# Twenty-four transposes of the identity ahead of B's, and ScalarE's copy of B's table moved ahead of its split of A, in a multi-adapter LoRA kernel

## The edit

TensorE transposes the identity 24 times into the first bank of `t_bank` as soon as the identity is made, before it waits for B; the results are overwritten. ScalarE's two copies of B's table come ahead of its three copies for the split of A instead of behind them. Nothing else differs.

```diff
--- before.py
+++ after.py
@@ -31,6 +31,7 @@
     A_BY_DVE = (0, 2, 4, 6)
     B_HOME, A_HOME, PARTS_HOME = TILES - 1, TILES - 2, TILES - 6
     B_OWN = CHUNKS * RANK
+    WARM_UPS = 24
 
     rows = x.rearrange("s t d -> (s t) d").rearrange("(n p) d -> p n d", p=P)
     out_rows = out.rearrange("s t d -> (s t) d").rearrange("(n p) d -> p n d", p=P)
@@ -185,6 +186,8 @@
         @block.tensor
         def _(pe):
             pe.wait_ge(ident_steps, 2)
+            for _ in range(WARM_UPS):
+                nc.tensor.transpose(t_bank[0][:, 0:P], ident[:, :], ident[:, :])
 
             pe.wait_ge(b_loaded, 16)
             for unit in range(B_UNITS):
@@ -279,18 +282,18 @@
             act.dma_start(b_nat, b_in.rearrange("a r i -> (a r) i")).then_inc(b_loaded, 16)
             act.dma_start(id_row[:, :], ids.rearrange("(o s) -> o s", o=1)).then_inc(ids_loaded, 16)
 
-            act.wait_ge(a_loaded, 16)
-            for h in range(HALVES):
-                nc.scalar.copy(a_rounded(h, 1, 0), a_nat[:, :, h, :, :]).then_inc(a_high_act, 1)
-            act.wait_ge(a_rest_dve, 1)
-            nc.scalar.copy(a_rounded(0, 1, 1), a_part(0, 0, 1)).then_inc(a_rest_act, 1)
-
             for unit in range(B_UNITS):
                 act.wait_ge(t_filled, unit + 1)
                 nc.scalar.copy(
                     b_table[:, :].rearrange("p (a c r) -> p c a r", a=ADAPTERS, c=CHUNKS)
                     [:, unit * HALF:(unit + 1) * HALF],
                     t_bank[unit][:, :].rearrange("p (c a r) -> p c a r", c=HALF, a=ADAPTERS)).then_inc(t_copied, 1)
+
+            act.wait_ge(a_loaded, 16)
+            for h in range(HALVES):
+                nc.scalar.copy(a_rounded(h, 1, 0), a_nat[:, :, h, :, :]).then_inc(a_high_act, 1)
+            act.wait_ge(a_rest_dve, 1)
+            nc.scalar.copy(a_rounded(0, 1, 1), a_part(0, 0, 1)).then_inc(a_rest_act, 1)
 
             def copy_x(duo, unit):
                 tile, half = unit // 2, unit % 2
```

## The computation

```python
B_sel = B[adapter_ids]                        # (64, 16, 1024)
A_sel = A[adapter_ids]                        # (64, 1024, 16)
Bx = jnp.einsum('bni,bri->bnr', x, B_sel)
out = jnp.einsum('bnr,bor->bno', Bx, A_sel)
return x + out * SCALING
```

## Baseline

| what | value |
|---|---|
| median of 3 runs | 99.81 us (99.6 to 101.11) |
| the profiled execution | 99.22 us, span 97.3 us |
| mean granted TensorE clock | 0.971 of full |
| busy: PE, GpSimd, VectorE, ScalarE | 78.8, 66.9, 58.4, 53.7 us |
| moved by DMA | 34.83 MB, mean 358 GB/s |
| first gather of the A table on GpSimd | 17.56 us |
| GpSimd's last gathers and doubling end | 90.90 us |

### Profiler output for the unedited kernel

How to read it: one execution, slowest core, us unless ns; L and a number is a source line. 1 busy time by engine, 2 the same in 40 slices (tenths; PEclk the granted TensorE clock), 3 DMA queues, 4 the chain that set the end, 5 groups by cost and what they waited for, 6 DMA issues and landing times.

```text
span 97.3 us, 3676 instructions
## 1 busy us (share of the span) xinstructions
PE 78.8 (81%) x1448; PEld 61.7 (63%) x1448; DVE 58.4 (60%) x105; ACT 53.7 (55%) x138; POOL 66.9 (69%) x152
## 2 busy tenths in 40 slices
PE   0070999995999999999989999999999999824620
PEld 0060999883687877878757758787876878522300
DVE  0027055030587695969684839677695959587970
ACT  1328548894476757476666737676747567430000
POOL 6000550729739898999889797979798989989100
PEclk9999999999999999999999999999999999999855
DMA  1999999999999999999999999999997666555596
GB/s 25 312 323 406 409 412 414 407 404 417 404 409 407 409 402 411 414 397 411 419 406 414 411 412 424 407 412 412 411 372 320 259 269 247 221 222 215 215 392 254
DMA packets 11202, 34.83 MB, mean 358 GB/s; under 512 B 2866, under 2 KB 2866, under 8 KB 11186
## 3 DMA queue, kind: packets, MB, share of 16 engines
q1 hardware_dynamic: 11040, 34.08, 88.7%
q10 hardware_dynamic: 146, 0.52, 1.6%
HBM read 17.83 MB, written 16.78 MB: 355 GB/s over the span
## 4 chain that ended last, share of the span: by engine, by line
PE 74%; DMA 6%; POOL 5%; issue 5%; DVE 4%; ACT 1%; POOLq 1%
PE t_bank L218 35%; PE bx_bank L231 19%; PE y_banks L251 17%; DMA x_all<-in_A 6%; PE y_banks L209 5%; POOL a_duo L161 4%; DVE x_all L360 3%; DVE x_all L335 1%; ACT x_all L286 1%; DVE x_all L338 1%; ACT b_table L290 1%; POOL b_duo L150 0%; POOLq L42 0%; POOL bx_parts L168 0%; POOLq L161 0%
## 5 line engine op out<-in xcount | busy, mean ns | idle before, releaser
L360 DVE TENSOR_TENSOR x_all<-y_banks,x_all 128x1024 f32<-128x1024 f32 x32 | 39.2, 1224 | 19.1 <-PE y_banks L251 18.5
L298 ACT COPY x_t<-t_bank 128x512 f32<-128x512 f32 x64 | 34.6, 590 | 21.2 <-PE t_bank L218 21.1
L161 POOL CAST a_duo<-a_table 128x512 fp32r x64 | 36.7, 616 | 4.3 <-ACT a_table L303 4.0
L218 PE MATMUL t_bank<-ident,x_all 128*128 128x128 f32 x256 | 35.9, 284 | 3.0 <-ACT b_table L290 2.4
L218 PEld LDWEIGHTS t_bank<-ident,x_all 128*128 128x128 f32 x256 | 28.2, 143 | 9.8 <-issue 8.3
L150 POOL COPY b_duo<-b_table 128x256 f32 x64 | 22.9, 400 | 13.0 <-ACT b_table L290 8.3
L251 PE MATMUL y_banks<-a_duo,bx_parts 64*128 64x512 f32 x128 | 20.4, 427 | 4.4 <-POOL bx_parts L168 2.3
L231 PE MATMUL bx_bank<-x_t,b_duo 128*32 128x64 f32 x1024 | 21.2, 222 | 1.7 <-issue 1.3
L231 PEld LDWEIGHTS bx_bank<-x_t,b_duo 128*32 128x32 f32 x1024 | 15.8, 109 | 6.0 <-issue 5.0
L251 PEld LDWEIGHTS y_banks<-a_duo,bx_parts 64*128 64x128 f32 x128 | 11.6, 188 | 9.6 <-issue 5.2
L352 DVE TENSOR_TENSOR bx_parts<-bx_bank,bx_parts 32x64 fp32r<-32x64 f32 x64 | 14.1, 220 | 4.8 <-ACT bx_parts L313 3.7
(11 more groups left out here) (11 smaller groups left out, 5.3 us busy)
## 6 DMA issues: line engine op xcount, KB each, us to landing
out_y<-x_all SPq DMA_DIRECT2D x32, 512.0 KB, 7.3
x_all<-in_x SPq DMA_DIRECT2D x15, 1024.0 KB, 19.5
x_all<-in_x SPq DMA_DIRECT2D x2, 512.0 KB, 6.6
x_all<-in_B ACTq DMA_DIRECT2D x1, 512.0 KB, 4.3
x_all<-in_A SPq DMA_DIRECT2D x1, 512.0 KB, 6.0
id_row<-in_ids ACTq DMA_DIRECT2D x1, 0.2 KB
```

Of the source, the lines that this page charges most:

```text
L161: last = nc.gpsimd.tensor_copy(a_duo[duo % 2][:, k, :], a_table[:, bass.ds(adapters[k] * BANK, BANK)])
L218: last = nc.tensor.transpose(t_bank[unit % 2][:, c * P:(c + 1) * P], x_all[:, 2 * duo + tile, at:at + P], ident[:, :])
L298: nc.scalar.copy(x_t[duo % 2][:, half * HALF:(half + 1) * HALF, tile, :], t_bank[unit % 2][:, :].rearrange("p (c n) -> p c n", c=HALF)).th ...
L360: nc.vector.tensor_tensor(here, y_banks[tile][:, :], here, ALU.add).then_inc(y_drained, 1)
```

## Expected

The prediction took TensorE as the chain in the first 18 us, where the tables are made. An earlier start of A's units (1.7 us) plus faster first 16 (0.9) made 2.6 us, some perhaps lost: 97.3 us, range 96.4 to 98.7.

## Measured

Change in run time: -3.2%.

The changed kernel takes 96.29 us (median of 10 runs, 95.63 to 96.97) against 100.28 us for the kernel before in the same runs (98.86 to 101.11): ratio 0.968, 95% interval 0.9635 to 0.973, faster. Medians are of all runs, while the ratio leaves out runs more than 1.5% above the fastest of their kernel, so it differs from the quotient of the medians, 0.960.

What follows compares the result with a forecast made beforehand.

Steps and rivals of the forecast that it cites:

- the same two terms: Start of the kernel, making the tables: A's units start 1.7 us earlier, and their first 16 take 0.9 us less.
- Both mechanisms of the prediction: Table making: ScalarE copies B's table earlier, so TensorE waits less; the 24 warm-ups bring TensorE to its fast pace sooner.
- The warm-ups end near 6.3 us, and B's transposes near 7.3.: TensorE's start: 24 warm-ups from 1.47 take about 4.9 us; B's eight, now fast, end no earlier than before.
- ScalarE is done with A's split at 9.6, and A's units start at 9.7.: ScalarE copies B's table at 6.8 to 7.9, then A's three copies; A's units start 1.7 us earlier.
- fit in between: The first tile's transposes on TensorE fit in while ScalarE does its copies, before A's units start at 9.7.
- the forecast path: ScalarE copies B's table, then does A's three copies until 9.6; A's units on TensorE start at 9.7.
- A's first 16 take 1.9 us instead of 2.85.: A's first 16 units on TensorE, if it stays fast: 0.9 us more gain.
- Some may be lost in ScalarE's queue.: Part of the 2.6 us may be lost, since ScalarE now takes the first tile's copies after A's; no size given.
- What comes earlier there comes earlier at the end.: Time gained in the first 18 us should reach the kernel's end, since DMA has slack in the last quarter.
- The strongest way to no gain: All 24 warm-ups slow, B's transposes wait until 7.3, A's units start near 10.7, slow: gain under 1 us, time 99.2.

## Review

### Why the prediction was right

The forecast was 97.3 us (96.4 to 98.7) from 99.81, a gain of 2.5 us, with a chance of 0.64 for faster by over 2%. The measured ratio of 0.968 makes 96.6 us of 99.81, a gain of 3.2; the medians were 96.29, just under the range, and 100.28. The main cause is that TensorE gets through the making of the tables sooner: GpSimd's first gather of A, which every later duo follows, starts at 14.68 us instead of 17.56. That is 2.88 us, and the prediction had 2.6, in the same two terms: A's first transposes start 1.96 us earlier (9.34 instead of 11.30; the forecast 1.7 counts from 11.3 to 11.5), and the first 16 of them take 0.91 us less (forecast 0.9).

Both mechanisms of the prediction are there, and each was tried alone. With the new order of ScalarE's copies alone the kernel took 98.07 us (ratio 0.985), with the 24 warm-ups alone 97.10 and 97.46 us on two chips (0.969 and 0.981), with both 96.05 us on the second chip (0.970) and 96.29 us at first (0.968). The gather of A started at 15.99 us with the order alone, 16.08 and 15.99 with the warm-ups alone, 14.68 and 14.77 with both. So the order gives TensorE an earlier start (the first tile at 8.21 instead of 9.57) and 1.57 us at the gather, the warm-ups make it fast from B's transposes on and give 1.48 to 1.57, and together they give 2.79 to 2.88, nearly the sum.

Point by point:

- *The warm-ups end near 6.3 us, and B's transposes near 7.3.* In the first trace they ended sooner. The 24 took 4.27 us from 1.52, where 4.9 had been estimated, and B's eight ended at 6.67 instead of 7.12, though they began 0.45 later. In the second trace with both parts the 24 took 4.69 and B's eight ended at 7.09, no earlier than before, as forecast; the warm-ups were then on the chain that ended last.
- *ScalarE is done with A's split at 9.6, and A's units start at 9.7.* They started at 9.34, and in that trace it was not ScalarE (done at 8.90) that held them. TensorE waited 1.60 us for the first tile of x, which landed at 8.22, and A's units followed its eight transposes. The prediction had these "fit in between"; they were the path. In the second trace the forecast path held: ScalarE ended its split at 9.31, TensorE waited 0.24 us for it, and A's units started at 9.42. The two paths nearly tie. The prediction had not priced the load of x, and that it came so near the start of A's units is partly luck.
- *A's first 16 take 1.9 us instead of 2.85.* They took 1.94.
- *Some may be lost in ScalarE's queue.* In the first trace nothing was: it copied the first tile from 8.96, and TensorE did not wait for it. In the second it was the 0.24 us.
- *What comes earlier there comes earlier at the end.* It does, and more: GpSimd's last doubling came 3.89 us earlier. The extra 1.0 was not forecast. From the first gather of A to the last doubling it took 72.94 and 73.00 us in two traces of the kernel before, 72.28 with the order alone, 72.58 and 71.49 with the warm-ups alone, 71.93 and 71.90 with both. In this stretch TensorE's pauses with no semaphore to wait for add up to 1.9, 2.0, 1.3, 2.0, 0.8, 1.2 and 1.3 us, and without them 70.6 to 71.0 is left in all seven. (The pause ahead of the very last multiplication by B, 0.11 and 0.46 us with both parts, isn't counted, since TensorE waited for GpSimd right behind it.) So these pauses account for most of the difference. The longest, 1.28 and 1.32 us in the kernel before, ended 1.41 and 1.35 us after a packet of instructions had landed; in the changed kernel that packet landed in time. But with the warm-ups alone the pauses came to 2.0 us in one trace and 0.8 in the other, so how much of the 1.0 the change gives every time isn't known.
- The tail gives 0.5 back: the last adds start 1.26 us behind the last multiplications instead of 0.77, at a granted clock of 0.50 instead of 0.64. An unchanged run of the kernel before had 1.26 too, so this comes with the run and not with the change.

The strongest way to no gain, all warm-ups slow, did not occur: about 14 of 24 ran slow, as TensorE's stretches in the changed kernel show (start and end, length, busy, number of matmuls that touch the stretch, granted clock, DMA share, GB/s):

```profile
1.50:3.50 2.00, 1.98 (x10) 1.00 0.70 198
3.50:4.50 1.00, 1.00 (x6) 1.00 1.02 323
4.50:5.60 1.10, 1.10 (x12) 1.00 1.23 277
```

In the last stretch twice as many fit into nearly the same time as in the one before it. The column's 1.00 means nothing ahead of 4.51 us, where the trace's clock records begin.

### What to carry to other kernels

Read idle time at the start twice: as a wait that an order of copies can shorten, and as time in which TensorE could be working up to its fast pace, since a slow first stretch on the path costs as much as a wait. Put the work that frees a buffer for the engine on the path ahead of work that is only wanted later, even if both are ready. Before pricing such a gain, look for what comes next in line, here the load of x's first tile at 8.22 us: it bounds how much earlier anything behind it can start. And where a trace puts a pause down to nothing, lay the DMA's packets of instructions beside it before you credit its going to the change.

### What the hardware showed

TensorE's slow start doesn't show in the granted-clock column, which says 1.00 from the first slice on, while eight transposes take 1.94 us and later 1.04. It does show in the trace's clock records, from which the column is made: they begin with a grant of 1.00, the level of 2.4 GHz, at 13.22 us in the kernel before and at 4.51 us in the changed one, and ahead of the first record the column has nothing to go by. Right there the transposes go from 421 to 273 ns each, and from 0.213 us apart to 0.109; in the other five traces the first record (from 4.64 to 15.39 us) falls together with that step too. No record gives the level ahead of it, but the doubled spacing is that of 1.2 GHz. The Trainium skill, "TensorE: Matmul & The Clock Gate", Part 1 (the HAM clock gate), says that the slow clock is the default and that activity releases it; the trace agrees, as the 24 warm-ups begin at 421 ns each (the median) and the last end at 272. The Trainium skill, "TensorE: Matmul & The Clock Gate", Part 4 (PE-mode transpose), says that the full clock doesn't engage for transposes; here, with float32 identity transposes and nothing else on TensorE, it did.

When the clock rises differs from run to run: in two runs of the kernel before at 13.22 and 15.39 us, A's first 16 transposes took 2.85 and 3.62 us, and the first gather of A moved by 1.15 us with it. With the warm-ups this falls into the wait for B, and they took 4.27, 4.34, 4.46 and 4.69 us in four traces, while the eight transposes of B took 1.04 in each. The times did not clearly grow steadier by it: with both parts the runs spread over 1.3 and 0.75 us and with the warm-ups alone over 1.6 and 1.95, where the kernel before spread over 1.15 to 2.25. The fast pace outlasted a wait of 3.07 us. Near the end the clock fell 1.62 us into a wait of 2.31 (86.43 us in the changed kernel), after another wait of 1.38 shortly before.

TensorE's pauses with no semaphore to wait for, short ones of about 0.2 us ahead of the multiplications by A left out, lie at evenly spaced places in its instructions: in the kernel before after 215 and 708 matmuls, in the changed kernel after 463, 587, 1206 and 1455, which are 215 plus nearly whole multiples of 124. Their length varied from 0.1 to 1.32 us, and in most such places there was none. Each belongs to one 16 KB packet of the instruction queue: in all seven traces the matmul at such a place started 1.25 us or more after its packet had landed, and every pause there ended 1.26 to 1.59 us after. By this timing TensorE stands when the packet comes late; what sets when a packet is fetched stays open.
